# A graph-attention layer on one core: a new fixed order of every engine's stages

## The chip, the core and the metric

The kernel runs on one core of a Trainium2 chip. The metric is the device time of one execution in microseconds (us), lower is better. The kernel is written for the engines directly: PE (TensorE, matrix multiply and transpose), DVE (VectorE), ACT (ScalarE), POOL (GpSimd, which here issues the indirect DMAs) and SP (which issues the plain DMAs). Each engine has a program of its own and takes its instructions strictly in order; a wait on a semaphore holds up everything behind it on that engine.

## What is computed

x is 16 batches of 1024 rows by 256; `adj` is one 1024 x 1024 graph for all of them; H = 512, O = 256. Cut to what matters:

```python
def _gat(inp, adj_mask, W, a):
    h = inp @ W
    f1, f2 = h @ a[:F_, 0], h @ a[F_:, 0]
    e = leaky_relu(f1[:, :, None] + f2[:, None, :], 0.2)
    if adj_mask is not None:
        e = where(adj_mask[None] > 0, e, -9e15)
    return elu(einsum('bij,bjf->bif', softmax(e, axis=2), h))

out = relu(x @ mlp1_w + mlp1_b)
residual = out
out = _gat(relu(out), None, W_fc, a_fc)          # attention of all rows to all rows
out = elu(out) + residual
out = relu(out @ mlp2_w + mlp2_b)
residual = out
out = _gat(relu(out), adj, W_hand, a_hand)       # attention within the graph
out = relu(elu(out) + residual)
return layernorm(x + out)
```

## The kernel before, in words

A batch has NT = 8 tiles of 128 rows, or NQ = 4 quarters of 256. Names are functions of the engines' programs, called with a batch and a tile (or quarter, or half).

- `mlp1(b, q, h)` (PE, L338), evacuated by `o1_evac` (ACT L999, DVE L618); `o1_high` (ACT L1009) and `o1_low` (DVE L609) split the result in two parts, and `proj1(b, t, a)` (PE, L320 to L322, three products for the two parts) multiplies by W_fc; `h1_evac` and `h1_evac_b` (ACT L1017, L1025) write it to `rows`.
- The first attention has no mask, and so needs no 1024 x 1024 matrix. exp(leaky_relu(f1+f2)) is one product where f1+f2 > 0 and another elsewhere. The rows are therefore sorted by f2, running sums are made from both sides, and each row i reads two of these sums at the place where f2 passes -f1. `f2_spread` (PE L364), `f2_copy` (ACT L1032), `rank` (DVE L656, L659) with `below` (PE L377) and `places` (L673) find each row's place; `sign` (ACT L1049) and `starts` (DVE) the place that each row reads. `columns`, `all_max` (POOL L1289, once a batch), `shifts` and `factors` give the scale. `scatter` (POOL L1300) writes the rows in sorted order to DRAM, `load_sorted` (SP) brings them back.
- `v_parts`, `u_low` (DVE), `u_high` (ACT), `sums_v`, `sums_u` (PE L384, L385), `v_evac`, `u_evac` (ACT L1077, L1069) and `store_v`, `store_u` (SP) make the running sums within a tile of 128 and store them in `sums`. `load_totals` (SP) brings the tiles' totals back, `carry` (PE L417) adds them up over tiles, `carry_evac` (ACT L1084) and `store_carry` (SP) put them in `carries`.
- `gather(b, t)` (POOL L1313) reads 128 rows of `sums` into one of SG = 4 buffers of `got`; `gather_carry(b, t)` (POOL L1324) reads 128 rows of `carries` and adds them to the same buffer by an accumulating DMA, so it waits until the gather has landed. Each moves 128 rows of 1032 numbers. Then `gather_sum` (DVE L720, and `rz` L723), `exp1` (ACT L1095, L1098, L1100), `elu1` (DVE L733), `g_transpose` (PE L428), `g_sum` (DVE L743), `g_high` (ACT L1108), `g_low` (DVE L609), and `mlp2` (PE, L320 to L322) with `o2_evac`.
- The second attention is a full masked softmax: `proj2` (PE L460), `h2_evac`, `g2_scaled`, `g2_spread` (L469), `g2_copy`, and for each tile `logits` (DVE L771, L774), `attend` (ACT L1143), two `p_transpose` (PE L484), two `p_copy` (ACT L1151, DVE L783), `agg` (PE L494, L497), `heads`, `exp2` (ACT L1160), `elu2` (DVE L798, L801), then `norm_in` (DVE L810), `rstd` (POOL L1332), `norm_out` (L822). `load_res` (SP) loads x into `vb`, in which the result is made, and `store_out` stores it.

The order of all this is written out by hand. Every engine has a function `body(i)`, run for i from -4 to 15, which calls its stages for batch i+4 (`mlp1` of its first quarters), i+3 (first attention up to the carries), i+2 (from the gathers to `g2_copy`) and i+1 (second attention). A call for a batch that isn't there does nothing. The change touches only these five lists.

Three things tie the stages together beyond the data itself. One SBUF tile, `share`, holds by turns `e1b` and `q1b` (the ELU of the first attention), `gfb` (its transposed sum), `f2row`, and `stag` (the running sums on their way to DRAM):

```python
stag = share[:, 0:4 * R].rearrange("p (w s n) -> p w s n", w=2, s=2)
f2row = share[:, 4 * R:4 * R + N]
e1b = share[:, 0:2 * H].rearrange("p (s n) -> p s n", s=2)
q1b = share[:, 2 * H:4 * H].rearrange("p (s n) -> p s n", s=2)
gfb = share[:, 4 * R:4 * R + N].rearrange("p (k n) -> p k n", k=KH)
```

A gather reuses its buffer after four tiles (`w.wait_ge(S["q1"], n - SG + 1)`, `q1` being counted by `elu1`). And the eight PSUM banks are fixed: `p_transpose` has one bank, so its second half waits for the copy of the first.

Of the kernel before, what the change touches and what calls it, by code (L numbers as in the profile page):

```python
# [35 lines left out]
def gnn_layer_kernel(nc, xT, x, adj, adjT, w1, b1, w2, b2, wf, af, wh, ah, keep_dram, out):  # L36
# [24 lines left out]
    with ExitStack() as ctx:  # L61
# [129 lines left out]
        def _(sp):  # L191
# [63 lines left out]
            def body(i):  # L255
                store_carry(i + 2)
# [3 lines left out]
                load_res(i + 1, 1)  # L260
                load_x(i + 4, 0)
                load_x(i + 4, 1)
                store_out(i + 1, 0)
                load_x(i + 4, 2)
                load_res(i + 1, 2)
# [6 lines left out]
                load_sorted(i + 3, 5)  # L272
                store_out(i + 1, 1)
                load_sorted(i + 3, 3)
                load_sorted(i + 3, 4)
                store_v(i + 3, 0)
                store_u(i + 3, 0)
                store_v(i + 3, 1)
                store_u(i + 3, 1)
                store_v(i + 3, 2)  # L280
                load_res(i + 1, 3)
# [7 lines left out]
                store_v(i + 3, 6)  # L289
                store_u(i + 3, 6)  # L290
                store_v(i + 3, 7)
                store_u(i + 3, 7)
                load_totals(i + 3)

# [21 lines left out]
        def _(pe):  # L316
# [184 lines left out]
            def body(i):  # L501
                mlp1(i + 3, 2, 0)
                mlp1(i + 3, 2, 1)
                p_transpose(i + 1, 0, 0)
                proj1(i + 3, 2, 0)
                p_transpose(i + 1, 0, 1)
# [4 lines left out]
                agg(i + 1, 0)  # L511
                p_transpose(i + 1, 2, 0)
                proj1(i + 3, 3, 1)
                mlp1(i + 3, 3, 0)
                p_transpose(i + 1, 2, 1)
                mlp1(i + 3, 3, 1)
                g_transpose(i + 2, 0)
                agg(i + 1, 1)
                g_transpose(i + 2, 1)
                proj1(i + 3, 4, 0)  # L520
                g_transpose(i + 2, 2)
                p_transpose(i + 1, 3, 0)
# [12 lines left out]
                g_transpose(i + 2, 5)
                proj1(i + 3, 7, 0)
                agg(i + 1, 3)
                g_transpose(i + 2, 6)
                proj1(i + 3, 7, 1)
                g_transpose(i + 2, 7)  # L540
                mlp2(i + 2, 1)
# [9 lines left out]
                mlp1(i + 4, 0, 1)  # L551
                below(i + 3, 4)
                below(i + 3, 5)
                p_transpose(i + 1, 5, 1)
                below(i + 3, 6)
                below(i + 3, 7)
                mlp1(i + 4, 1, 0)
                p_transpose(i + 1, 6, 0)
                agg(i + 1, 5)
                p_transpose(i + 1, 6, 1)  # L560
                mlp1(i + 4, 1, 1)
# [3 lines left out]
                mlp2(i + 2, 3)  # L565
                agg(i + 1, 7)
                proj1(i + 4, 0, 0)
                proj1(i + 4, 0, 1)
                sums_v(i + 3, 0)
                sums_u(i + 3, 0)  # L570
                proj2(i + 2, 0)
                sums_v(i + 3, 1)
                sums_u(i + 3, 1)
                proj2(i + 2, 1)
                sums_v(i + 3, 2)
                sums_u(i + 3, 2)
# [12 lines left out]
                sums_u(i + 3, 6)
                proj2(i + 2, 7)  # L590
# [10 lines left out]
            for i in range(-4, B):  # L601
                body(i)
# [386 lines left out]
        def _(act):  # L989
# [288 lines left out]
            for i in range(-4, B):  # L1278
                body(i)
# [144 lines left out]
```

## Time and profile before

| what | value |
|---|---|
| median of 3 runs | 2346.69 us (2346.48 to 2352.01) |
| the profiled execution | 2354.34 us, its span 2352.6 us |
| busy: PE, DVE, ACT, POOL | 1944.4, 1574.5, 1449.3, 585.9 us |
| mean granted clock of PE | 0.905 |
| data moved by DMA | 332.29 MB |

The span is the time from the first to the last instruction in the profile. Busy times are per engine and overlap. A busy PE is not a PE at its peak: its matmuls are pipelined, and the granted clock says at what share of full speed it ran. "Landing" is the time from the issue of a DMA to its last byte.

### The profile page before, as it was taken

The page shows a single profiled execution, that of the slowest core. Times are in us where ns is not written, and L with a number is a line of the kernel's source. Part 1 is how long each engine was busy: PE and PEld are TensorE (multiplying, and loading weights), DVE is VectorE, ACT ScalarE, POOL GpSimd, SP SyncE. Part 2 cuts the span into 40 slices and gives each one's busy share as a digit, 9 for nine tenths or more (in the row PEclk, how much of TensorE's full clock was granted, in tenths as well). Part 3 has the DMA queues.
Part 4 walks back from the last instruction along what each step waited for, and adds up shares of the span by engine and source line. Part 5 has one row for each costly group of instructions (what it writes and reads, how often), then busy time and mean ns, then how long its engine had stood idle before and what let it go on. Part 6 is the DMA issues. An engine that isn't in the chain of part 4 may idle for free.

```text
span 2352.6 us, 36943 instructions
## 1 busy us (share of the span) xinstructions
PE 1944.4 (83%) x11968; PEld 1717.9 (73%) x11968; DVE 1574.5 (67%) x3498; ACT 1449.3 (62%) x2689; POOL 585.9 (25%) x573
## 2 busy tenths in 40 slices
PE   4676989798988989898898979989897988877675
PEld 4665878777877878787787778778787877776554
DVE  4434767675866767586677758677775867776655
ACT  1545766575766657576666657666665766765543
POOL 0132222223222222323222222322223232222200
PEclk8777989998989989899999999999998999988788
DMA  4363637356363745636273564637266463726510
GB/s 148 122 164 117 183 85 219 87 200 144 131 169 79 222 90 203 141 131 179 86 218 78 205 140 149 163 88 227 64 206 139 158 160 99 203 69 202 117 36 28
DMA packets 142836, 332.29 MB, mean 141 GB/s; under 512 B 16147, under 2 KB 33299, under 8 KB 142645
## 3 DMA queue, kind: packets, MB, share of 16 engines
q0 software_dynamic: 47104, 169.11, 28.8%
q1 hardware_dynamic: 95540, 160.82, 20.3%
q8 instruction: 98, 1.61, 0.3%
q14 instruction: 94, 0.76, 0.1%
HBM read 210.51 MB, written 119.35 MB: 140 GB/s over the span
## 4 chain that ended last, share of the span: by engine, by line
DMA 39%; PE 19%; DVE 13%; issue 12%; ACT 9%; POOL 6%; SPq 1%; POOLq 1%; ACTq 0%; DVEq 0%
DMA got<-sums,idx 21%; POOL got L1324 6%; DMA got<-carries,idx 5%; PE pair L497 5%; DMA carries<-share 4%; DMA sums<-share 4%; PE pair L338 2%; PE pair L460 2%; ACT signs L1049 2%; DVE xm L771 2%; PE pair L417 2%; DVE xb L609 1%; DMA vb<-in_x 1%; PE pair L384 1%; PE pair L320 1%
## 5 line engine op out<-in xcount | busy, mean ns | idle before, releaser
L497 PE MATMUL pair<-h,pt 128*128 128x256 f32 x2048 | 484.0, 390 | 0.0
L497 PEld LDWEIGHTS pair<-h,pt 128*128 128x128 f32 x2048 | 393.6, 198 | 54.0
L1324 POOL DMA_INDIRECT got<-carries,idx x128 | 218.1, 1704 | 604.7 <-DMA got<-sums,idx 329.9
L320 PE MATMUL pair<-wfh,o1h 128*128 128x258 f32 x1024 | 325.1, 317 | 40.2 <-issue 23.9
L720 DVE SCALAR_TENSOR_TENSOR got<-got,bc 128x516 f32<-128x516 f32 x128 | 96.8, 756 | 366.8 <-DMA got<-carries,idx 366.6
L1095 ACT ACTIVATE share<-got,one,rz 128x512 f32<-128x512 f32 x128 | 104.1, 814 | 362.5 <-DVE rz L723 362.5
L322 PE MATMUL pair<-wfh,o1l 128*128 128x258 f32 x1024 | 307.0, 300 | 0.0
L321 PE MATMUL pair<-wfl,o1h 128*128 128x258 f32 x1024 | 306.7, 300 | 0.0
L338 PE MATMUL pair<-xf,w1f 128*128 128x256 f32 x1024 | 290.0, 438 | 18.7 <-DMA xf<-in_xT 12.4
L338 PEld LDWEIGHTS pair<-xf,w1f 128*128 128x128 f32 x1024 | 217.6, 221 | 61.8 <-issue 28.6
L320 PEld LDWEIGHTS pair<-wfh,o1h 128*128 128x128 f32 x1024 | 211.2, 206 | 45.1 <-issue 44.2
L484 PE MATMUL pair<-ident,xm 128*128 128x128 f32 x1024 | 169.3, 291 | 85.4 <-ACT pt L1151 60.5
L321 PEld LDWEIGHTS pair<-wfl,o1h 128*128 128x128 f32 x1024 | 212.8, 208 | 0.5
L322 PEld LDWEIGHTS pair<-wfh,o1l 128*128 128x128 f32 x1024 | 212.4, 207 | 0.0
L484 PEld LDWEIGHTS pair<-ident,xm 128*128 128x128 f32 x1024 | 125.2, 148 | 117.4 <-ACT pt L1151 74.7
L771 DVE SCALAR_TENSOR_TENSOR xm<-g2row,g1s 128x1024 f32<-128x1024 f32 x128 | 163.9, 1281 | 38.5 <-ACT g2row L1136 38.2
L428 PE MATMUL pair<-ident,share 128*128 128x128 f32 x512 | 96.2, 320 | 112.2 <-DVE share L733 112.2
L1300 POOL DMA_INDIRECT sorted_rows<-rows,idx x128 | 145.5, 1137 | 173.2 <-DVE idx L673 139.2
L1313 POOL DMA_INDIRECT got<-sums,idx x128 | 141.1, 1102 | 145.8 <-DMA sums<-share 111.6
L1143 ACT ACTIVATE xm<-xm,mn 128x1024 f32<-128x1024 f32 x128 | 146.1, 1141 | 37.2 <-DVE mn L774 37.2
L428 PEld LDWEIGHTS pair<-ident,share 128*128 128x128 f32 x512 | 70.3, 163 | 131.9 <-DVE share L733 127.6
L774 DVE CUSTOM_DVE_ANT_0 xm<-xm,noD 128x1024 f32<-128x1024 f32 x128 | 156.9, 1226 | 4.4
(134 smaller groups left out, 4482.1 us busy)
## 6 DMA issues: line engine op xcount, KB each, us to landing
sums<-share SPq DMA_DIRECT2D x256, 258.0 KB, 2.3
rows<-sorted_rows SPq DMA_DIRECT2D x128, 258.0 KB, 4.5
xf<-in_xT SPq DMA_DIRECT2D x64, 256.0 KB, 4.9
vb<-in_x SPq DMA_DIRECT2D x64, 256.0 KB, 3.8
out<-vb SPq DMA_DIRECT2D x64, 256.0 KB, 3.3
sorted_rows<-rows,idx POOLq DMA_INDIRECT x128, 3.8
got<-sums,idx POOLq DMA_INDIRECT x128, 5.7
got<-carries,idx POOLq DMA_INDIRECT x128, 6.4
```

What stands on the lines that cost most here:

```text
L320: nc.tensor.matmul(dst, ah_, bh_, start=start, stop=False)
L321: nc.tensor.matmul(dst, ah_, bl_, start=False, stop=False)
L322: return nc.tensor.matmul(dst, al_, bh_, start=False, stop=stop)
L338: mm = nc.tensor.matmul(bank[h][:, (m % 2) * Q:(m % 2 + 1) * Q], w1f[:, k, c], xf[:, q % 2, k, :], start=k == 0, stop=k == KF - 1)
L428: mm = nc.tensor.transpose(bank[2 + t % 2][:, m * P:(m + 1) * P], q1b[:, t % 2, m * P:(m + 1) * P], ident[:, :])
L484: mm = nc.tensor.transpose(bank[6][:, c * P:(c + 1) * P], xm[:, t % 2, n * P:(n + 1) * P], ident[:, :])
L497: mm = nc.tensor.matmul(bank[7][:, 0:O], pt[:, s, (c % 4) * P:(c % 4 + 1) * P], h2[:, c, 0:O], start=c == 0, stop=c == NT - 1)
L771: dve.scalar_tensor_tensor(y, g2row[:, 0, :], g1s[:, t:t + 1], g2row[:, 1, :], ALU.add, ALU.min)\
L774: dve.tensor_tensor_reduce(y, y, noD[:, t, :], GROW, 3e38, ALU.add, ALU.min, mn[:, t:t + 1])\
L1143: act.activation(a, a, ACT.Exp, bias=mn[:, c], scale=-1.0, accum_out=zs[:, t, 0:1]).then_inc(S["p_exp"], 1)
L1300: pool.indirect_dma_start(rows_d, bass.IndirectOffsetOnAxis(ap=idx1[:, t:t + 1], axis=0), rows[:, t, :], None).then_inc(S[f"st_row{t}"], 16)
L1324: pool.indirect_dma_start(got[:, n % SG, :], None, tab_c, bass.IndirectOffsetOnAxis(ap=idx3[:, 2, t:t + 1], axis=0), compute_op=ALU.add)\
```

## The change

All five `body` lists are written in another order, and some calls move over the boundary between two bodies with their batch index raised by one. No stage itself, no tile, no buffer and no wait is edited. The diff, cut to the places that the prediction speaks of (PE from the carry to `rank`, DVE around the gathers, ACT around carry and `exp1`, POOL whole):

```diff
@@ sync: body @@
             def body(i):
-                store_carry(i + 2)
                 store_out(i, 2)
                 load_res(i + 1, 0)
                 store_out(i, 3)
                 load_res(i + 1, 1)
...
                 load_sorted(i + 3, 0)
-                load_sorted(i + 3, 7)
                 load_sorted(i + 3, 1)
-                load_sorted(i + 3, 6)
-                load_x(i + 4, 3)
                 load_sorted(i + 3, 2)
...
                 load_totals(i + 3)
+                store_carry(i + 3)
@@ tensor: body @@
             def body(i):
-                mlp1(i + 3, 2, 0)
-                mlp1(i + 3, 2, 1)
-                p_transpose(i + 1, 0, 0)
-                proj1(i + 3, 2, 0)
-                p_transpose(i + 1, 0, 1)
...
                 f2_spread(i + 3)
                 mlp2(i + 2, 2)
-                agg(i + 1, 4)
+                agg(i + 1, 5)
                 below(i + 3, 0)
-                p_transpose(i + 1, 5, 0)
                 below(i + 3, 1)
...
                 proj1(i + 4, 1, 1)
+                mlp1(i + 4, 2, 0)
+                mlp1(i + 4, 2, 1)
                 carry(i + 3)
+                p_transpose(i + 2, 0, 0)
+                proj1(i + 4, 2, 0)
+                p_transpose(i + 2, 0, 1)
@@ vector: body @@
+                elu2(i + 1, 0)
+                norm_in(i + 1, 0)
                 gather_sum(i + 2, 0)
...
                 g2_scaled(i + 2)
...
+                logits(i + 2, 0)
+                logits(i + 2, 1)
+                o1_evac(i + 4, 2)
                 norm_out(i + 1, 2)
@@ scalar: body @@
+                exp1(i + 2, 4)
+                exp1(i + 2, 5)
+                exp2(i + 1, 3)
+                h1_evac(i + 3, 7)
+                p_copy(i + 1, 5)
                 exp1(i + 2, 6)
...
                 g2_copy(i + 2)
+                h1_evac_b(i + 4, 1)
+                o1_evac(i + 4, 2)
+                attend(i + 2, 0)
+                carry_evac(i + 3)
+                p_copy(i + 2, 0)
@@ gpsimd: body @@
             def body(i):
-                gather(i + 2, 1)
-                gather(i + 2, 2)
+                rstd(i, 3)
                 gather_carry(i + 2, 0)
                 gather_carry(i + 2, 1)
-                gather(i + 2, 3)
                 gather_carry(i + 2, 2)
                 gather_carry(i + 2, 3)
                 gather(i + 2, 4)
+                gather(i + 2, 5)
+                gather(i + 2, 6)
                 gather_carry(i + 2, 4)
-                gather(i + 2, 5)
+                gather(i + 2, 7)
                 gather_carry(i + 2, 5)
-                gather(i + 2, 6)
                 gather_carry(i + 2, 6)
-                gather(i + 2, 7)
+                rstd(i + 1, 0)
                 gather_carry(i + 2, 7)
                 all_max(i + 3)
-                rstd(i + 1, 0)
+                rstd(i + 1, 1)
...
                 scatter(i + 3, 7)
-                rstd(i + 1, 1)
                 rstd(i + 1, 2)
-                rstd(i + 1, 3)
                 gather(i + 3, 0)
+                gather(i + 3, 1)
+                gather(i + 3, 2)
+                gather(i + 3, 3)
```

How instructions stand on POOL between one batch's scatter and the next `all_max` (L1313 are gathers of `sums`, L1324 of `carries`, L1332 and L1334 are `rstd`). Before:

```order
L1300 DMA sorted_rows<-rows,idx 1024x516 x8
L1332 TENSOR_TENSOR rst<-bmv,epsc 128x2
L1334 TENSOR_TENSOR rsd<-rst,powh 128x2
...
L1313 DMA got<-sums,idx 128x1032 x3
L1324 DMA got<-carries,idx 128x1032 x2
L1313 DMA got<-sums,idx 128x1032
L1324 DMA got<-carries,idx 128x1032 x2
L1313 DMA got<-sums,idx 128x1032
L1324 DMA got<-carries,idx 128x1032
L1313 DMA got<-sums,idx 128x1032
L1324 DMA got<-carries,idx 128x1032
```

and with the change:

```order
L1300 DMA sorted_rows<-rows,idx 1024x516 x8
L1332 TENSOR_TENSOR rst<-bmv,epsc 128x2
L1334 TENSOR_TENSOR rsd<-rst,powh 128x2
L1313 DMA got<-sums,idx 128x1032 x4
L1332 TENSOR_TENSOR rst<-bmv,epsc 128x2
L1334 TENSOR_TENSOR rsd<-rst,powh 128x2
L1324 DMA got<-carries,idx 128x1032 x4
L1313 DMA got<-sums,idx 128x1032 x3
L1324 DMA got<-carries,idx 128x1032
L1313 DMA got<-sums,idx 128x1032
L1324 DMA got<-carries,idx 128x1032 x2
```

From tile 4 on, one gather stood between two carries; now three gathers stand ahead of carry 4.

On PE around the carry of a batch (L469 is `g2_spread`, L338 `mlp1`, L417 `carry`, L484 `p_transpose`; `proj1` left out). Before:

```order
L469 MATMUL pair<-ident,gs 128x128 x8
...
L417 MATMUL pair<-share,others 17x258 x4
L338 MATMUL pair<-xf,w1f 128x256 x8
L484 MATMUL pair<-ident,xm 128x128 x4
```

and with the change:

```order
L469 MATMUL pair<-ident,gs 128x128 x8
...
L338 MATMUL pair<-xf,w1f 128x256 x8
L417 MATMUL pair<-share,others 17x258 x4
L484 MATMUL pair<-ident,xm 128x128 x4
```

Two `mlp1` blocks of the next batch, which stood behind the carry, now stand ahead of it.

On DVE ahead of the first `gather_sum` of a batch (L720; L771 and L774 are `logits`, L783 `p_copy`, L798 and L801 `elu2`, L810 to L814 `norm_in`). Before:

```order
L783 COPY pt<-pair 128x512
L609 TENSOR_TENSOR o1l<-o1f,o1h 128x1024
L720 SCALAR_TENSOR_TENSOR got<-got,bc 128x516
L723 RECIPROCAL rz<-got 128x2
L771 SCALAR_TENSOR_TENSOR xm<-g2row,g1s 128x1024
```

and with the change:

```order
L774 ISA mn 128x1
L798 SCALAR_TENSOR_TENSOR qb<-pair,rz,eb 128x256
L801 SCALAR_TENSOR_TENSOR qb<-qb,pair 128x256
L810 SCALAR_TENSOR_TENSOR vb<-qb,vb 128x256
L812 BN_STATS bst<-vb 128x6
L814 BN_AGGR bmv<-bst 128x2
L720 SCALAR_TENSOR_TENSOR got<-got,bc 128x516
```

The second attention's `elu2(0)` and `norm_in(0)` now stand ahead of the first gathered tile.

## Rows read from the trace of the kernel before

**Rows 1.** The page, busy time and share of the span by engine

```profile
PE 1944.4 (83%) x11968; PEld 1717.9 (73%) x11968; DVE 1574.5 (67%) x3498; ACT 1449.3 (62%) x2689; POOL 585.9 (25%) x573
```

**Rows 2.** The page, the chain that ended last, by line

```profile
DMA got<-sums,idx 21%; POOL got L1324 6%; DMA got<-carries,idx 5%; PE pair L497 5%; DMA carries<-share 4%; DMA sums<-share 4%; PE pair L338 2%; PE pair L460 2%; ACT signs L1049 2%; DVE xm L771 2%; PE pair L417 2%; DVE xb L609 1%; DMA vb<-in_x 1%; PE pair L384 1%; PE pair L320 1%
```

**Rows 3.** One line's instructions (L1289): ns min/median/max, first and last start

```profile
L1289 POOL PARTITION_ALL_REDUCE fall<-fmx x16: 348/447/458, 74.9 to 2097.2; - x16
```

**Rows 4.** Stages of one period; the first line names the columns

```profile
core 0: us, PE busy (x) PEld busy (x) DVE busy (x) ACT busy (x) POOL busy (x), PEclk, DMA share, GB/s
1014.70:1050.00 35.30, 33.37 (x221) 28.77 (x221) 28.97 (x81) 27.52 (x53) 12.53 (x14) 1.00 0.47 154
1084.00:1097.00 13.00, 10.95 (x66) 9.43 (x64) 7.42 (x14) 7.87 (x14) 5.21 (x5) 1.00 0.94 207
1014.70:1150.20 135.50, 118.44 (x753) 104.90 (x753) 96.70 (x215) 90.00 (x168) 36.18 (x35) 0.94 0.53 150
...
1066.00:1146.00 80.00, 65.20 (x393) 57.14 (x391) 48.38 (x86) 46.32 (x82) 22.21 (x16) 0.89 0.54 131
```

**Rows 5.** The chain from 1075 to 1140: start us, us, what

```profile
1084.92 9.39 DMA got<-sums,idx
...
1124.03 5.58 DMA got<-sums,idx
```

**Rows 6.** Who waited for whom: us in total, times, longest us

```profile
ACT share L1095 <- DVE rz L723: 362.5, 111, 8.3
POOL got L1324 <- DMA got<-sums,idx: 329.9, 56, 8.5
```

**Rows 7.** Timeline, first carry gather and `f2_copy`: start us, us, engine, line, [idle before <-releaser]

```profile
1081.15 1.60 POOL L1324 DMA_INDIRECT got<-carries,idx  x1 [7.81 <-DMA carries<-share]
...
1150.42 1.03 ACT L1032 ACTIVATE share<-pair 128x1024 f32<-128x1024 f32 x1 [1.29 <-DVE xb L609]
```

**Rows 8.** Timeline behind the first carry; median landings; landing range of `got`

```profile
1088.40 0.75 DVE L720 SCALAR_TENSOR_TENSOR got<-got,bc 128x516 f32<-128x516 f32 x1 [1.61 <-DMA got<-carries,idx]
...
1091.53 0.55 ACT L1160 ACTIVATE eb<-pair,one,rz 128x256 f32<-128x256 f32 x1
...
got<-sums,idx POOLq DMA_INDIRECT x128, 5.7
got<-carries,idx POOLq DMA_INDIRECT x128, 6.4
...
DMA to landing us min/median/max: 4.3/6.0/12.3
```

**Rows 9.** The chain, PE's pieces at the full clock: start us, us, what

```profile
1020.39 1.83 PE pair L338 x8
...
1043.18 3.46 PE pair L497 x16
...
1170.48 0.44 PE pair L484 x4
```

**Rows 10.** Timeline of PE, one period: columns as in rows 7

```profile
1011.96 0.36 PE L320 MATMUL pair<-xb,w2h 128*128 128x256 f32 x1
...
1046.29 0.47 PE L320 MATMUL pair<-wfh,o1h 128*128 128x258 f32 x1
...
1049.36 0.28 PE L384 MATMUL pair<-xb,m_ge 128*128 128x258 f32 x1
...
1069.88 2.85 PE L417 MATMUL pair<-share,others 8*17 8x258 f32 x8 [1.95 <-DMA share<-sums]
1072.66 6.12 PE L338 MATMUL pair<-xf,w1f 128*128 128x256 f32 x16
...
1099.09 0.44 PE L494 MATMUL pair<-ident,o2f 128*128 128x128 f32 x2 [2.66 <-DVE qb L801]
...
1129.63 1.12 PE L428 MATMUL pair<-ident,share 128*128 128x128 f32 x4 [1.73 <-DVE share L733]
...
1146.33 1.06 PE L364 MATMUL pair<-ident,fc 128*128 128x128 f32 x8 [2.04 <-DVE fc L633]
```

**Rows 11.** Timeline of SP's queue, two steps behind the carry's store

```profile
1074.60 0.45 SPq L253 DMA_DIRECT2D out<-vb  x1
1081.07 0.36 SPq L247 DMA_DIRECT2D vb<-in_x  x1
```

More of the change, by code:

```diff
@@ L550, in body @@
                 below(i + 3, 3)
-                mlp1(i + 4, 0, 1)
+                p_transpose(i + 1, 6, 0)
                 below(i + 3, 4)
                 below(i + 3, 5)
-                p_transpose(i + 1, 5, 1)
+                p_transpose(i + 1, 6, 1)
                 below(i + 3, 6)
                 below(i + 3, 7)
[L557 to L561, printed above, removed]
+                mlp2(i + 2, 3)
+                mlp1(i + 4, 0, 1)
                 p_transpose(i + 1, 7, 0)
@@ L839, in body @@
                 gather_sum(i + 2, 2)
-                elu2(i + 1, 0)
-                p_copy(i + 1, 2)
+                gather_sum(i + 2, 3)
                 elu1(i + 2, 1)
-                gather_sum(i + 2, 3)
+                g_sum(i + 2, 0)
+                heads(i + 1, 2)
+                o1_evac(i + 3, 3)
                 elu1(i + 2, 2)
-                g_sum(i + 2, 0)
-                o1_evac(i + 3, 3)
+                g_sum(i + 2, 1)
+                elu2(i + 1, 1)
                 logits(i + 1, 4)
-                g_sum(i + 2, 1)
@@ L849, in body @@
                 elu1(i + 2, 3)
-                norm_in(i + 1, 0)
-                elu2(i + 1, 1)
-                o1_low(i + 3, 3)
-                gather_sum(i + 2, 4)
                 p_copy(i + 1, 3)
                 g_low(i + 2, 0)
+                o1_low(i + 3, 3)
                 norm_in(i + 1, 1)
-                heads(i + 1, 2)
+                elu2(i + 1, 2)
+                logits(i + 1, 5)
+                g_sum(i + 2, 2)
+                g_sum(i + 2, 3)
+                heads(i + 1, 3)
@@ L858, in body @@
+                gather_sum(i + 2, 4)
+                p_copy(i + 1, 4)
+                g_low(i + 2, 1)
                 gather_sum(i + 2, 5)
-                g_sum(i + 2, 2)
                 elu1(i + 2, 4)
-                g_sum(i + 2, 3)
-                elu2(i + 1, 2)
+                norm_in(i + 1, 2)
                 gather_sum(i + 2, 6)
+                heads(i + 1, 4)
                 elu1(i + 2, 5)
-                g_low(i + 2, 1)
+                g_sum(i + 2, 4)
+                elu2(i + 1, 3)
@@ L866, in body @@
+                g_sum(i + 2, 5)
                 gather_sum(i + 2, 7)
-                g_sum(i + 2, 4)
-                heads(i + 1, 3)
+                logits(i + 1, 6)
+                columns(i + 3)
                 elu1(i + 2, 6)
-                g_sum(i + 2, 5)
+                g_low(i + 2, 2)
                 elu1(i + 2, 7)
-                p_copy(i + 1, 4)
-                g_low(i + 2, 2)
-                logits(i + 1, 5)
-                elu2(i + 1, 3)
+                norm_out(i + 1, 0)
@@ L876, in body @@
                 g_sum(i + 2, 6)
-                columns(i + 3)
-                norm_in(i + 1, 2)
                 g_sum(i + 2, 7)
+                p_copy(i + 1, 5)
+                elu2(i + 1, 4)
+                g_low(i + 2, 3)
                 norm_in(i + 1, 3)
-                shifts(i + 3)
-                g_low(i + 2, 3)
-                heads(i + 1, 4)
-                logits(i + 1, 6)
                 rank(i + 3, 0)
                 rank(i + 3, 1)
+                shifts(i + 3)
                 rank(i + 3, 2)
@@ L1194, in body @@
                 attend(i + 1, 4)
[L1195 to L1196 removed]
                 exp2(i + 1, 2)
                 p_copy(i + 1, 4)
[L1199 to L1200 removed]
                 h1_evac_b(i + 3, 5)
                 h1_evac(i + 3, 6)
+                attend(i + 1, 5)
+                g_high(i + 2, 1)
+                h1_evac_b(i + 3, 6)
+                exp1(i + 2, 4)
+                exp1(i + 2, 5)
+                exp2(i + 1, 3)
@@ L1203, in body @@
+                h1_evac(i + 3, 7)
+                p_copy(i + 1, 5)
                 exp1(i + 2, 6)
-                h1_evac_b(i + 3, 6)
+                h1_evac_b(i + 3, 7)
+                g_high(i + 2, 2)
                 exp1(i + 2, 7)
-                h1_evac(i + 3, 7)
-                g_high(i + 2, 2)
-                exp2(i + 1, 3)
-                h1_evac_b(i + 3, 7)
                 o2_evac(i + 2, 0)
-                attend(i + 1, 5)
+                exp2(i + 1, 4)
                 g_high(i + 2, 3)
+                o2_evac(i + 2, 1)
```

193 lines of the change are left out of this document (92 added, 101 removed).

## The prediction

> **What bounds the kernel now.** I read the busy line and the chain first. No engine is full: PE is busy 83% of the span, DVE 67%, ACT 62% [rows 1]. The largest item of the chain that ended last is a DMA, the gathers of `sums`, 21% [rows 2]. The kernel is periodic: `all_max` runs once a batch, 16 times from 74.9 to 2097.2 us, so a batch costs 2022.3/15 = 134.8 us, with 74.9 us ahead of these periods and 255.4 behind [rows 3]. I then read one period in stages [rows 4]. From 1014.7 to 1050 PE is nearly full (33.4 of 35.3 us) at a granted clock of 1.00; from 1066 to 1146 it is busy 65.2 of 80 us at 0.89. The slack is there, and there the gathers run.
>
> The chain in that stage shows why: gather of tile t, wait for its landing, carry of tile t, only then the gather of t+1. Five such gathers run from 1084.92 to 1124.03, 9.8 us apart [rows 5]. Over the run GpSimd waits 329.9 us for landed sums before a carry, and ACT 362.5 for `rz`, which comes out of the gathered rows [rows 6]. Two batches can't overlap here, since `share` holds `q1b` and `gfb` of one batch and `f2row` and `stag` of the next. A period is thus stage A, from the first carry gather (1081.15) to `f2_copy` (1150.42), 69.3 us, and stage B, the rest: rank, scatter, sums, totals, carry, up to the next first carry gather [rows 7].
>
> **The gather chain in the new order.** No instruction is added or removed. Gathers 0 to 3 go out together, then carries 0 to 3, then gathers 4, 5, 6 ahead of carry 4. There are still four buffers, so gather n waits for `elu1(n-4)`. From the first carry gather, `gather_sum(0)` starts after 7.25 us (1088.40), and ACT's three steps for tile 0 are over at 1091.53, 10.4 [rows 7, 8]; with `elu1` it is 11.3. Tiles 1 to 3 have landed behind it and pass at ACT's 2.3 each, with one `exp2` (1.5) between: `elu1(3)` at about 20. Gather 7 costs 1 us of POOL and 5.7 to landing, carry 7 0.5, 1.6 and 6.4 [rows 8]: 35.2. Sum, exponentials and `elu1`: 39.5; transpose, `g_sum`, `g_high`, `g_low`: 44 us, where it is 69.3.
>
> **But PE is next.** At the full clock a `mlp1` block takes 1.83, an `agg` 3.46 and two transposes of 0.11, a `p_transpose` (and a `g_transpose`, four alike) 0.44 [rows 9]. Twenty-four matmuls of `proj1` run from 1046.29 to 1049.36: 1.53 a block of twelve, and I take 3.07 for `mlp2` with its 24 of nearly the same width [rows 10]. Between carry matmul and `f2_spread` the old order has 4 `mlp1`, 12 `proj1`, 10 `p_transpose`, 4 `agg`, 8 `g_transpose` and 2 `mlp2`: 7.3+18.4+4.4+14.7+3.5+6.1 = 54.4 us of work in 1072.66 to 1146.33, 73.7 [rows 10]. So 19.3 are lost. The new order has two `mlp1` fewer (they went ahead of the carry), one `agg` and two `p_transpose` more: 55.3.
> - Of the loss, some comes from no gather, as the 2.66 before `agg` for DVE's `qb` [rows 10]; I keep 5 of it and add 2 for new waits: `exp1(6)` now stands behind `exp2(3)`, so behind `agg(3)`, and `gather_sum(0)` behind `elu2(0)` and `norm_in(0)`. The lower end keeps 3 us of loss in all, the upper 15.
> - The waits for `elu1` and `fc` (1.73, 2.04) and the half-speed columns behind such gaps go: the first 16 matmuls of `mlp1` there take 6.12 us, after PE had idled 1.95 and run slow through the carry, where 3.66 is their time at the full clock [rows 9, 10].
> So 55.3+7 = 62.3: **-11.4 us a period** (ends -15.4 and -3.4). To `f2_copy`, the old 77.8 become 66.4. The gather chain needs 8.5 (carry matmul to first carry gather) + 44 = 52.5 and has some 14 us of slack.
>
> On the clock, the Trainium skill (TensorE: Matmul & The Clock Gate, "HAM oscillation — how this bites in real kernels") says that idle gaps of PE leave the matmuls behind them at half rate. By that rule each wait removed gives back more than itself, and the end of 3 us is the likelier one, a period of 120. The trace agrees in kind, with 6.12 against 3.66.
>
> **Stage B.** From behind `f2_spread` (1011.96) to the first matmul of the sums (1049.36) are 37.4 us, 35.8 of them PE's work by the same prices. Now there are one `agg`, two `p_transpose` and one `proj1` less, and three `proj2` (four matmuls each, 0.9) more: -3.4. Against it, `below(0)` comes behind `agg(5)`, and ranks 2 to 7 on DVE wait for it, some 2 us. I take -1.5, nearer to PE's work since PE is the full engine here (ends -3.4 and +2). The sums go at ACT's pace as before: 0. In front of the carry stand two `mlp1` more, 3.7 us, where PE idled 1.95 [rows 10]: +1.7 (ends 0 and +4, if they run at half rate); ACT's `carry_evac` now comes behind `attend(0)`, ready before the later carry: 0. Sum of B: +0.2. SP's new order (eight `load_sorted` in a row, `load_x(2)` and `(3)` behind) lies under PE's full stage and costs nothing; without that cover a late load would cost its landing, bounded by a gather's 5.7.
>
> **Sum.** 15 periods x (-11.4+0.2) = -168. Batch 15's gathers lie behind the last period, where PE has less to do: from first carry gather to last `gather_sum` the chain is 1081.15 to about 1136.4 (12.4 behind the last gather's start) [rows 5, 7], 55; the new order needs 36.5: -18, of which I count 15. Total -183. The profiled execution took 2354.3 us (span 2352.6): 2171. The median of the runs is 7.6 below it, so about **2163 us**, a period of 123.6. PE's work in a period is some 113 us, so nothing goes below 2352.6 - 15x21.8 - 18, about 2010.
>
> **Rivals.**
> 1. *The new order meshes better* (3 us lost in A, B at -3.4+1.7): -17 a period, 2060 to 2100. For: the slack of the gather chain. Against: DVE is busy 96.7 and ACT 90.0 of 135.5 us [rows 4]; in 117 us that is 83% and 77%, each in a fixed order.
> 2. *Other waits take the place* (15 lost in A, B at +2 or more): -4 to -1 a period, 2270 to 2320. For: every engine runs in order, and this order has new crossings at `exp2(3)`, `below(0)` and the carry.
> 3. *The transfers share what there is.* From 1084 to 1097 the DMA engines are busy 0.94, and the gather at 1084.92 lands after 9.39 us, not 5.6 [rows 4, 5]. If each overlapped gather and carry takes that, the 52.5 become 61: still inside PE's 66.4. With the longest landing, 12.3 [rows 8], it is 71: a gain of 7 a period, 2235. The Trainium skill (DMA: Bandwidth & Descriptors, "Issuing engines are not separate DMA queues") says that all DMAs run on the same 16 engines and interleave; by it, issuing ahead brings no bandwidth, which speaks for this rival. Against it: the DMA share from 1066 to 1146 is 0.54, 43 us of work in a stage of over 60 [rows 4].
> 4. *Slower.* On DVE `gather_sum(0)` now stands behind `norm_in(0)`, which needs the store of `vb` and then its load; these start behind `store_carry`, the load at 1081.07, when the store has landed after 6.4 us [rows 11]. With both some 2 us later and 6.4 each, `norm_in(0)` is ready at about 89, in time for the first carry's landing. With 12.3 each it is 101, `elu1(0)` comes at 106, PE stands 12 us at `g_transpose(0)`, and stage A ends where it does now; each us more is a loss. At 14 each, with four gathers and the carry's store beside them, +3 a period: 2395.
> That the order isn't followed can't be: queues and engines take instructions as written.
>
> **How the numbers follow.** Forecast (period 119 to 128) 0.56; rival 1 0.13; rival 2 0.14; rival 3 0.10; rival 4 0.05; effects that cancel 0.02. A measurement of this kernel tells 0.3%, 7 us. Faster 0.56+0.13+0.14+0.10 = 0.93, same 0.02, slower 0.05. The range takes the forecast's own (2095 to 2230) and the near part of rivals 1, 2 and 3: 2085 to 2280.
>
> **What would show it.** In the new profile: a period near 124; GpSimd's wait for `got<-sums` far below 329.9 (under 100), ACT's for `rz` near 150; gathers 4, 5, 6 some 3 us apart; granted clock up from 0.905 to 0.94 or more; PE at 88% or above; the carry matmul some 2 us later behind the sums. If PE loses above 12 us in stage A, rival 2 is right; if landings are near 12 us and DVE still waits for carries, rival 3; if `norm_in(0)` waits for `vb`, rival 4. The prediction is wrong if stage B grows by more than 4 us or the period stays above 129.

## The result, and the profile after

The changed kernel takes 2078.79 us (median of 4 runs, 2076.38 to 2083.41) against 2349.35 for the kernel before on the same chip: a ratio of 0.8844, 95% interval 0.8812 to 0.8876. A second measurement on another occasion gave 0.8814 (0.8785 to 0.8844), from three of its four executions: the fourth took 3657.11 us, in the slow state, and is left out of the ratio. It is faster, as forecast, but by 11.6% where 7.9% was named; the time lies 6 us below the range of 2085 to 2280.

The page of the kernel after, busy time by engine, answers to [rows 1]; its chain by engine and by line to [rows 2]:

```profile
span 2076.2 us, 36947 instructions
PE 1847.4 (89%) x11968; PEld 1650.5 (79%) x11968; DVE 1573.2 (76%) x3498; ACT 1454.7 (70%) x2689; POOL 583.5 (28%) x573
...
PE 56%; DMA 17%; issue 11%; DVE 7%; ACT 5%; POOL 3%; SPq 1%; POOLq 0%; ACTq 0%; DVEq 0%
PE pair L497 16%; DMA got<-carries,idx 9%; PE pair L338 6%; PE pair L320 6%; PE pair L322 6%; PE pair L321 6%; DMA sums<-share 4%; PE pair L460 3%; POOL got L1324 3%; PE pair L484 2%; PE pair L428 2%; PE pair L384 2%; PE pair L417 2%; ACT share L1077 1%; PE pair L385 1%
```

DVE, ACT and POOL do what they did; PE's busy time fell by 97 us with the same instructions, because more of them ran at the full clock: in the clock records the stretches at half rate (1.2 GHz) add up to 447.7 us before and 191.2 after, and the mean granted clock rose from 0.905 to 0.954. The gathers of `sums` have left the chain, but for one of 4.60 us at its start (152.67). One line's instructions of the kernel after, `all_max`, against [rows 3]:

```profile
L1289 POOL PARTITION_ALL_REDUCE fall<-fmx x16: 380/773/791, 69.8 to 1841.3; - x16
```

A period is (1841.3-69.8)/15 = 118.1 us, was 134.8. Of the 276.4 us that the span lost, 250.8 are in the 15 periods, 5.1 ahead of them and 20.5 behind (234.9 for 255.4).

The stages of one period of the kernel after, from carry matmul to `f2_spread`, on to the first matmul of the sums, on to the next carry, and (984 to 997) where most gathers are in flight; columns as in [rows 4]:

```profile
952.00:1012.80 60.80, 57.65 (x389) 52.62 (x389) 50.72 (x98) 44.58 (x79) 24.87 (x22) 0.97 0.69 159
1013.50:1045.80 32.30, 31.52 (x213) 27.66 (x211) 26.68 (x86) 25.96 (x52) 10.00 (x12) 1.00 0.51 170
1045.80:1068.10 22.30, 21.70 (x145) 19.77 (x144) 18.88 (x33) 19.35 (x39) 1.10 (x1) 1.00 0.63 229
984.00:997.00 13.00, 13.00 (x100) 12.51 (x99) 12.76 (x23) 8.50 (x16) 10.55 (x8) 1.00 0.93 207
```

PE is full in the last two stages and busy 57.7 of 60.8 us in the first; the clock there is 0.97. GpSimd's timeline of one batch of the kernel after shows the new spacing:

```profile
1079.76 1.64 POOL L1324 DMA_INDIRECT got<-carries,idx  x1 [6.34 <-DMA carries<-share]
...
1093.61 0.98 POOL L1313 DMA_INDIRECT got<-sums,idx  x1 [6.64 <-DVE share L733]
1098.62 0.96 POOL L1313 DMA_INDIRECT got<-sums,idx  x1 [4.03 <-DVE share L733]
1102.09 1.51 POOL L1313 DMA_INDIRECT got<-sums,idx  x1 [2.51 <-issue]
1103.90 1.58 POOL L1324 DMA_INDIRECT got<-carries,idx  x1 [0.30 <-issue]
1105.79 1.51 POOL L1313 DMA_INDIRECT got<-sums,idx  x1 [0.30 <-issue]
```

Gathers 4 to 7 go out within 12.2 us, and what the first two wait for is `elu1` (L733), which frees their buffer, no longer a landing. The waits of the kernel after, against [rows 6]:

```profile
DVE got L720 <- DMA got<-carries,idx: 150.1, 74, 11.5
...
ACT xm L1143 <- DVE mn L774: 94.6, 64, 3.0
PE pair L428 <- DVE share L733: 92.3, 36, 9.4
ACT share L1095 <- DVE rz L723: 87.9, 64, 7.9
```

GpSimd's wait for landed sums fell from 329.9 us to 5.8; ACT's for `rz` fell from 362.5 to 87.9. The DMAs of the kernel after, KB each and median us to landing, against [rows 8]:

```profile
got<-sums,idx POOLq DMA_INDIRECT x128, 6.1
got<-carries,idx POOLq DMA_INDIRECT x128, 9.1
```

The trace has the carries' landings for tiles 2, 3, 6 and 7 only. Their means in periods 3 to 13 are 9.6, 10.2, 8.5 and 7.4 us; before they were 10.6, 6.2, 5.9 and 6.2, since the first three carries went out together then too. So the overlapped ones of tiles 3, 6 and 7 land later, as if they shared the engines. The first carry's landing did not change (8.0 us before, 8.0 in the second measurement of the change). What became later ahead of it is the store of the carries: 8.9 us from its issue to the first carry gather, for 7.2.

To compare stages fairly I took the start times of carry (L417), `f2_spread` (L364), first sums (L384) and first carry gather (L1324) of every batch from the timelines, and their means over periods 3 to 13, in us (these periods are up to 2 us longer than the mean over all 15; the table's differences below 0.3 us are no finding):

| kernel | ratio to before | carry to `f2_spread` | to sums | to next carry | period | carry to first carry gather |
|---|---|---|---|---|---|---|
| before | 1 | 76.4 | 38.4 | 21.6 | 136.4 | 10.6 |
| the change | 0.8844 | 62.3 | 33.3 | 23.2 | 118.8 | 12.0 |
| the change again | 0.8814 | 62.6 | 33.1 | 23.0 | 118.7 | 11.9 |
| gathers only | 0.9164 | 64.9 | 37.4 | 21.2 | 123.6 | 12.0 |
| serial gathers | 0.953 | 71.6 | 35.4 | 23.1 | 130.1 | 9.7 |
| carry first | 0.8859 | 63.7 | 33.1 | 22.7 | 119.5 | 12.1 |
| filler before | 0.9959 | 76.4 | 38.5 | 21.5 | 136.3 | 10.6 |
| agg(4) back | 0.9313 | 62.7 | 41.3 | 23.0 | 127.0 | 11.7 |
| below first | 0.9139 | 62.6 | 38.6 | 23.1 | 124.3 | 11.9 |
| two ahead | 0.9066 | 65.8 | 33.1 | 23.2 | 122.1 | 9.1 |
| three ahead | 0.8866 | 63.6 | 33.1 | 23.5 | 120.1 | 9.7 |
| hole filled | 0.8983 | 64.6 | 33.4 | 23.0 | 121.0 | 12.1 |
| filled less | 0.8949 | 64.4 | 33.1 | 23.5 | 121.0 | 11.8 |

In what follows the third column is called stage A, with the carry itself, and the fourth stage B. Of the 14.1 us that stage A lost, 8.2 are waits of PE (12.7 before, 4.5 after) and 5.9 are busy time, although PE has about 0.9 us more work there by the prediction's prices. That comes from the clock: PE was at half rate for 18.9 us of this stage in a period before and for 4.3 after. So close to half of stage A's gain is columns that no longer run slow behind waits.

### The profile page after: what moved, and what is told of

The parts are those of the page before. It is cut to its first block, busy times and chain, and to the rows that moved or that the text cites. A ratio compares the mean times of both kernels' runs of the same rounds, so it can differ in the third digit from the quotient of the medians.

```text
span 2076.2 us, 36947 instructions
## 1 busy us (share of the span) xinstructions
PE 1847.4 (89%) x11968; PEld 1650.5 (79%) x11968; DVE 1573.2 (76%) x3498; ACT 1454.7 (70%) x2689; POOL 583.5 (28%) x573
## 3 DMA queue, kind: packets, MB, share of 16 engines
q0 software_dynamic: 47104, 169.11, 33.3%
## 4 chain that ended last, share of the span: by engine, by line
PE 56%; DMA 17%; issue 11%; DVE 7%; ACT 5%; POOL 3%; SPq 1%; POOLq 0%; ACTq 0%; DVEq 0%
PE pair L497 16%; DMA got<-carries,idx 9%; PE pair L338 6%; PE pair L320 6%; PE pair L322 6%; PE pair L321 6%; DMA sums<-share 4%; PE pair L460 3%; POOL got L1324 3%; PE pair L484 2%; PE pair L428 2%; PE pair L384 2%; PE pair L417 2%; ACT share L1077 1%; PE pair L385 1%
## 5 line engine op out<-in xcount | busy, mean ns | idle before, releaser
L497 PE MATMUL pair<-h,pt 128*128 128x256 f32 x2048 | 472.1, 384 | 0.0
L1313 POOL DMA_INDIRECT got<-sums,idx x128 | 148.3, 1159 | 681.7 <-DMA sums<-share 464.2
L320 PE MATMUL pair<-wfh,o1h 128*128 128x258 f32 x1024 | 313.5, 306 | 22.7 <-DVE o1l L609 22.5
L321 PE MATMUL pair<-wfl,o1h 128*128 128x258 f32 x1024 | 293.2, 286 | 0.0
L322 PE MATMUL pair<-wfh,o1l 128*128 128x258 f32 x1024 | 293.0, 286 | 0.0
L338 PE MATMUL pair<-xf,w1f 128*128 128x256 f32 x1024 | 266.5, 411 | 16.4 <-DMA xf<-in_xT 12.4
L1324 POOL DMA_INDIRECT got<-carries,idx x128 | 227.3, 1776 | 159.2 <-DMA carries<-share 122.0
L338 PEld LDWEIGHTS pair<-xf,w1f 128*128 128x128 f32 x1024 | 205.9, 209 | 47.7 <-issue 19.5
L320 PEld LDWEIGHTS pair<-wfh,o1h 128*128 128x128 f32 x1024 | 198.0, 193 | 25.7 <-DVE o1l L609 23.9
L720 DVE SCALAR_TENSOR_TENSOR got<-got,bc 128x516 f32<-128x516 f32 x128 | 95.9, 749 | 150.1 <-DMA got<-carries,idx 150.1
L321 PEld LDWEIGHTS pair<-wfl,o1h 128*128 128x128 f32 x1024 | 199.0, 194 | 0.9
L322 PEld LDWEIGHTS pair<-wfh,o1l 128*128 128x128 f32 x1024 | 198.1, 193 | 0.0
L484 PE MATMUL pair<-ident,xm 128*128 128x128 f32 x1024 | 166.6, 288 | 24.0 <-ACT pt L1151 14.0
L771 DVE SCALAR_TENSOR_TENSOR xm<-g2row,g1s 128x1024 f32<-128x1024 f32 x128 | 164.1, 1282 | 21.7 <-ACT g2row L1136 21.7
L1300 POOL DMA_INDIRECT sorted_rows<-rows,idx x128 | 129.7, 1013 | 174.7 <-DVE idx L673 140.6
L1095 ACT ACTIVATE share<-got,one,rz 128x512 f32<-128x512 f32 x128 | 103.7, 810 | 90.3 <-DVE rz L723 87.9
L428 PE MATMUL pair<-ident,share 128*128 128x128 f32 x512 | 83.6, 294 | 92.5 <-DVE share L733 92.3
L774 DVE CUSTOM_DVE_ANT_0 xm<-xm,noD 128x1024 f32<-128x1024 f32 x128 | 156.9, 1226 | 4.4
L484 PEld LDWEIGHTS pair<-ident,xm 128*128 128x128 f32 x1024 | 124.4, 147 | 42.5 <-issue 20.2
L320 PE MATMUL pair<-xb,w2h 128*128 128x256 f32 x512 | 151.1, 295 | 0.0
```

The source lines that it names most:

```text
L320: nc.tensor.matmul(dst, ah_, bh_, start=start, stop=False)
L321: nc.tensor.matmul(dst, ah_, bl_, start=False, stop=False)
L322: return nc.tensor.matmul(dst, al_, bh_, start=False, stop=stop)
L338: mm = nc.tensor.matmul(bank[h][:, (m % 2) * Q:(m % 2 + 1) * Q], w1f[:, k, c], xf[:, q % 2, k, :], start=k == 0, stop=k == KF - 1)
L484: mm = nc.tensor.transpose(bank[6][:, c * P:(c + 1) * P], xm[:, t % 2, n * P:(n + 1) * P], ident[:, :])
L497: mm = nc.tensor.matmul(bank[7][:, 0:O], pt[:, s, (c % 4) * P:(c % 4 + 1) * P], h2[:, c, 0:O], start=c == 0, stop=c == NT - 1)
```

## The experiments

### Which part of the change it was: gathers only, and all but the gathers

The kernel before with GpSimd's list alone changed:

```diff
                 gather(i + 2, 1)
                 gather(i + 2, 2)
+                gather(i + 2, 3)
                 gather_carry(i + 2, 0)
                 gather_carry(i + 2, 1)
-                gather(i + 2, 3)
                 gather_carry(i + 2, 2)
                 gather_carry(i + 2, 3)
                 gather(i + 2, 4)
+                gather(i + 2, 5)
+                gather(i + 2, 6)
                 gather_carry(i + 2, 4)
-                gather(i + 2, 5)
+                gather(i + 2, 7)
                 gather_carry(i + 2, 5)
-                gather(i + 2, 6)
                 gather_carry(i + 2, 6)
-                gather(i + 2, 7)
                 gather_carry(i + 2, 7)
```

> The old order on every engine, only GpSimd's gathers moved ahead of their carries (four, then 4, 5, 6 ahead of carry 4). If the serial gathers alone made stage A long, about 10 us a period go: near 2200 us, GpSimd's wait for landed sums under 100. If the gain needs DVE's, ACT's and PE's orders as well, since these take tiles 4 to 7 at the old places, under 3 us a period go: 2300 to 2345.

Measured: 2156.91 us, ratio 0.9164 (0.9137 to 0.9192), period 3 to 13 down 12.8 us. This is the first theory's side, and more than it said. And the reverse, the changed kernel with the gathers one by one as before (gather 3 behind two carries, each of 4 to 7 just ahead of its own carry):

> The new order on every engine, only the gathers again one by one between the carries. If the gathers ahead are the cause, stage A (first carry gather to f2_copy) goes from 54 back to about 69 us and the time to 2270 to 2310. If the other engines' orders carried the gain, it stays below 2130.

Measured: 2246.78 us, ratio 0.953 (0.9509 to 0.955), between the two expectations (2270 to 2310, and below 2130). First carry gather to `f2_copy` went from 54.1 back to 65.5 us. So the gathers ahead are the larger part (-8.4% alone) and the other engines' orders a smaller one of their own (-4.7% alone); the product 0.873 is a little better than the 0.8844 of both, so about 1% is gained by either and only once (that last step is arithmetic on the ratios, not a run). Their places differ, as the table shows: the gathers shorten the stage behind the carry (76.4 to 64.9) and leave the stage behind `f2_spread` nearly alone (38.4 to 37.4); that one only falls with the orders.

The waits of the run with gathers only, where tiles come early but PE's old order stands:

```profile
PE pair L484 <- ACT pt L1151: 88.6, 38, 8.1
...
POOL got L1324 <- DMA got<-sums,idx: 32.2, 18, 3.5
```

and of the run with serial gathers:

```profile
POOL got L1324 <- DMA got<-sums,idx: 298.5, 56, 7.6
...
PE pair L428 <- DVE share L733: 215.0, 79, 8.7
```

In the first PE waits for the second attention's copies (L1151). In the second it waits for `elu1`: in periods 3 to 13, 6.9 us a period at tiles 0 and 1 and 5.0 at tiles 5 to 7, where the changed kernel has 4.4 at tiles 0 and 1 and nothing later.

### The carry and the two mlp1 blocks

The changed kernel with `carry` ahead of `mlp1(i + 4, 2, 0)` and `(2, 1)` on PE, and `carry_evac` ahead of `h1_evac_b`, `o1_evac` and `attend(0)` on ACT.

> The changed kernel with the carry (PE and ACT) again ahead of the two mlp1 blocks. If PE is what bounds stage A, the idle of 2 us before the carry and the slow clock behind it come back, +2.5 to +4 us a period: 2115 to 2140. If the gather chain bounds it, the earlier carry is worth 1.5 to 3 us a period: 2035 to 2055.

Measured: 2088.59 us, ratio 0.8859 (0.8841 to 0.8878), which can't be told from the change's 0.8844 with certainty: neither theory's number. The traced period is 0.7 us longer: the carry starts only 0.5 us earlier behind the sums, and stage A is 1.4 us longer. The trace shows why it is so little either way. Without the two blocks PE waits 2.7 us a period before the carry, where the changed kernel has almost no wait; behind it the carry takes 2.9 us for 1.9 and the sixteen matmuls of `mlp1` 6.0 (mean) for 3.6; but they fill PE's wait for `elu1`, which falls from 4.5 to 0.9 us. The +1.7 that the prediction put on this place was right against the kernel before (measured +1.6, 21.6 to 23.2).

### Whether an idle gap costs clock: a filler before the carry

```diff
-                w.wait_ge(S["ld_t"], 32 * b + 32)
                 w.wait_ge(S["u_out"], NT * b + NT)
                 w.wait_ge(S["v_out"], NT * b + NT)
+                for _ in range(4):
+                    nc.tensor.matmul(pair[1][:, 0, 0:2 * P], ident[:, :], whf[:, 0, 0:2 * P], start=True, stop=True)
+                w.wait_ge(S["ld_t"], 32 * b + 32)
```

> The kernel before with four extra matmuls (their result is overwritten) in the idle time before the carry. If the gap is what halves the clock, the carry takes 1.9 in place of 2.85 us and the sixteen mlp1 matmuls 3.7 in place of 6.1; since the gather chain bounds that stage only the carry's part shows, -1 us a period, 2330 to 2345. If the clock follows something else, both durations stay and the time is 2349 or a little above.

Measured: 2349.68 us, ratio 0.9959 (0.994 to 0.9977). The time itself lies above the first theory's 2330 to 2345; but the kernel before took 2355.73 beside it, and the ratio lies within that theory's. PE's timeline of this kernel (L415 is the filler, L419 the carry), against the last carry of [rows 10]:

```profile
1064.57 1.89 PE L415 MATMUL pair<-whf,ident 128*128 128x256 f32 x8
1066.70 1.91 PE L419 MATMUL pair<-share,others 8*17 8x258 f32 x8 [0.25 <-DMA share<-sums]
1068.55 3.72 PE L338 MATMUL pair<-xf,w1f 128*128 128x256 f32 x16
```

The `mlp1` pair takes 3.72 us in 14 of 15 batches (mean 3.8), in place of a mean of 5.5 (12 of 15 above 5.4), and the carry 1.9 for 2.3, from eight more matmul instructions. So here the half rate is caused by the gap. The stage behind it is not shorter, 76.4 us as before: PE's waits in it grew from 12.7 to 14.6, because PE was not the bound there. The expected 1 us a period is not in the trace either (136.3 for 136.4), so where the 0.4% comes from is not shown. The filler took the half-rate time in stage A only from 18.9 to 15.8 us a period, so it says little of what the clock gave in the change, where it fell to 4.3. The Trainium skill (TensorE: Matmul & The Clock Gate, "HAM oscillation — how this bites in real kernels") says that matmuls behind a wait of PE start at the lower clock; this run agrees, with 6.12 us behind an idle of 1.95 and 3.72 behind one of 0.25.

### Where stage B's 5 us came from: agg(4) back, below first

The changed kernel with `agg(4)` moved back over `f2_spread` into the place of `agg(5)`, and `agg(5)` behind the `below` group, `exp2(4)` and `elu2(4)` going with it:

```diff
                 p_transpose(i + 1, 5, 1)
-                agg(i + 1, 4)
...
                 mlp2(i + 2, 2)
-                agg(i + 1, 5)
+                agg(i + 1, 4)
                 below(i + 3, 0)
...
                 below(i + 3, 7)
+                agg(i + 1, 5)
                 mlp2(i + 2, 3)
```

> The changed kernel with agg(4) again behind f2_spread (and agg(5) behind the below group), exp2(4) and elu2(4) moved along on ACT and DVE. If stage B is as long as PE's work in it, f2_spread to sums grows from 33.3 by 3.7 to 37 us. If PE is what bounds stage A too, A gives the 3.7 back and the time stays at 2079 to 2090. If the gather chain bounds A, it doesn't, and the time is 2115 to 2140.

Measured: 2193.24 us, ratio 0.9313 (0.9266 to 0.9361): worse than any expectation. Stage A stays at 62.7 us although PE has 3.7 less to do in it; PE's wait before `g_transpose` only grew (from 4.5 to 7.7 us a period in the same batches). So stage A is not bound by PE's work in the changed kernel; `agg(4)` had been fitted into its waits at no cost. Stage B grew by 8.1, of which 3.7 are the block and 1.7 more waits of PE (for `elu2` and copies). The remaining 2.6 fit the clock: PE was at half rate for 6.2 us of this stage in a period, for 0.3 in the changed kernel.

> The changed kernel with below(0) and below(1) ahead of agg(5). If ranks waiting for below behind agg(5) cost the 2 us that the prediction put on them, 2 us a period go: about 2050. If stage B is PE's work from end to end, the order of the two changes nothing: 2072 to 2086.

The edit: `below(0)` and `below(1)` stand ahead of `agg(5)`. Measured: 2149.06 us, ratio 0.9139 (0.9085 to 0.9194): 3.3% worse than the change, against both theories. PE's timeline of this kernel:

```profile
1051.29 0.35 PE L377 MATMUL pair<-ones,above 128*128 128x1 bf16 x8 [2.41 <-DVE above L659]
1052.50 0.33 PE L377 MATMUL pair<-ones,above 128*128 128x1 bf16 x7 [0.85 <-DVE above L659]
...
1052.94 5.31 PE L497 MATMUL pair<-h,pt 128*128 128x256 f32 x16
```

and DVE's:

```profile
1060.21 0.35 DVE L656 SCALAR_TENSOR_TENSOR above<-share,fc,m_lt 128x128 bf16<-128x128 f32 x1 [5.50 <-PE pair L377]
```

PE is through `mlp2(2)` before DVE has finished `rank(0)`, since `f2row` comes only after `g_low(3)` and `f2_copy`. It waits 2.41 and 0.85 us; then `agg(5)` stands between `below(1)` and `below(2)` and runs slow behind these waits, 5.31 us for 3.62, and now DVE waits 5.50. Over periods 3 to 13 PE's waits in stage B are 4.2 us a period, for 0.8 in the changed kernel. In the changed kernel `agg(5)` lies just in that lag. PE's timeline of the kernel after, same place:

```profile
1016.61 3.62 PE L497 MATMUL pair<-h,pt 128*128 128x256 f32 x16
1020.07 0.52 PE L377 MATMUL pair<-ones,above 128*128 128x1 bf16 x15
```

and DVE's timeline, the starts of ranks 1 and 2 (L644 is the last instruction of `shifts`):

```profile
1018.82 0.34 DVE L656 SCALAR_TENSOR_TENSOR above<-share,fc,m_lt 128x128 bf16<-128x128 f32 x1
...
1020.16 0.22 DVE L644 TENSOR_SCALAR sc<-fc,fall 128x8 f32<-128x8 f32 x1
1020.51 0.35 DVE L656 SCALAR_TENSOR_TENSOR above<-share,fc,m_lt 128x128 bf16<-128x128 f32 x1
```

Rank 1 starts at 1018.82 and takes 1.3 us, `shifts` follows until 1020.38, and rank 2, which needs `below(0)`, starts at 1020.51. So `agg(5)` holds up DVE by no more than 0.13 us here, and PE goes from `agg(5)` to `below` without a wait.

### How many gathers ahead: two, three, four

Gathers 2 and 3 (or gather 3 alone) are put behind the first and second (the first) carry gather.

> The changed kernel with gathers 2 and 3 behind the first and second carry gather, so that two and not four gathers are in flight when the carries are stored. If the store of the carries shares the DMA engines with these gathers, the carry matmul to the first carry gather falls from 12.0 to about 9.7 us; where the gather chain sets PE's remaining wait the time goes to 2050 to 2065. If carries 2 and 3 become late instead, it is 2079 to 2110.

Measured: 2132.30 us, ratio 0.9066 (0.9022 to 0.9109). The carry store does land sooner, 9.1 for 12.0 us to the first carry gather, and yet stage A is 3.5 us longer: GpSimd's timeline shows carry 2 waiting for gather 2.

```profile
1105.86 0.98 POOL L1313 DMA_INDIRECT got<-sums,idx  x1 [0.30 <-issue]
1111.70 1.55 POOL L1324 DMA_INDIRECT got<-carries,idx  x1 [4.85 <-DMA got<-sums,idx]
```

What makes this dear is DVE's list, where `elu1(1)` stands behind `gather_sum(3)`. Measured from the carry, `gather_sum(3)` starts at 30.0 us for 28.4, `elu1(1)` ends at 31.6 for 30.0, and PE waits 3.9 us for it where it waited 0.4. Tile 0 came 1.2 us earlier (23.8 for 25.0), which wins back less.

> The changed kernel with gather 3 behind the first carry gather, so that three gathers and not four are in flight when the carries are stored. With two, the carry matmul to the first carry gather took 9.1 us in place of 12.0, but stage A was 3.5 us longer. If each gather in flight costs the store 1.4 us, it is 10.6 here. If the time lost with two came from carries 2 and 3 waiting for late gathers, gather 3 alone costs the half of it: 2095 to 2110. If the earlier first tile outweighs it, 2060 to 2075.

Measured: 2096.64 us, ratio 0.8866 (0.883 to 0.8901); as a ratio the expected "half of the cost" did not come (with two ahead it was 2.5%, here 0.3%), and it overlaps with the changed kernel. The first carry gather was at 9.7, not 10.6: the store's delay doesn't rise evenly with the gathers in flight; the fourth costs 2.2 us, the third 0.6. Counted from the store's issue it is 6.1, 6.7 and 8.9 us with two, three and four.

### The hole before g_transpose

The changed kernel still has PE waiting 4.5 us a period for `elu1`, 4.0 of it at tile 0. Both edits put work ahead of it (ACT's `h1_evac_b(3)` and `h1_evac(4)` go ahead of `exp1(0)`, DVE's `p_copy(2)` ahead of `gather_sum(0)`):

```diff
                 agg(i + 1, 1)
-                g_transpose(i + 2, 0)
                 p_transpose(i + 1, 3, 0)
                 mlp1(i + 3, 3, 1)
-                g_transpose(i + 2, 1)
                 proj1(i + 3, 5, 0)
+                g_transpose(i + 2, 0)
+                g_transpose(i + 2, 1)
```

> The changed kernel with p_transpose(3,0), mlp1(3,1) and proj1(5,0) ahead of g_transpose(0) on PE, h1_evac_b(3) and h1_evac(4) ahead of exp1(0) on ACT, p_copy(2) ahead of gather_sum(0) on DVE. If PE's 4.45 us a period before g_transpose are a hole that the first carry's landing leaves, 3.8 us of work fit in: stage A about 3.5 us shorter, 2025 to 2040. If the gather chain behind elu1(0) is the bound of stage A, the hole only moves to a later g_transpose: 2070 to 2085.

> As the run before, but proj1(5,0) left behind g_transpose(1). By the first theory 2.3 us of work fit in: 2045 to 2055. By the second 2070 to 2085.

Measured: 2113.11 us, ratio 0.8983 (0.8966 to 0.9), and 2106.37, ratio 0.8949 (0.8928 to 0.8971), with the change itself at 0.8814 beside them.

> The changed kernel as it is, on the same chip as the two before it, for their comparison: 2070 to 2090.

Measured: 2078.15 us (median of all four executions). Both edits lose, more than the second theory allowed. PE's timeline of the first of them:

```profile
1107.19 0.66 PE L428 MATMUL pair<-ident,share 128*128 128x128 f32 x4 [0.93 <-DVE share L733]
1112.20 1.12 PE L428 MATMUL pair<-ident,share 128*128 128x128 f32 x4 [4.35 <-DVE share L733]
```

The wait before tile 0 fell from 3.74 to 0.93, and 4.35 appeared before tile 1: `elu1(1)` comes 5 us behind `elu1(0)`, as it stands behind `gather_sum(3)` on DVE, and the blocks moved ahead had covered that. Over periods 3 to 13 the waits at tiles 0 and 1 go from 4.0 and 0.4 to 1.0 and 4.2. That is 0.8 us more, not the 2.3 that stage A grew; a new wait of 0.6 for `o1_evac` comes in, the half-rate time doubles (4.3 to 8.7 us a period), and `elu1` of tiles 6 and 7 comes 2.3 us later. Which of these sets the end of the stage is not shown. The kernel after, same place:

```profile
1092.87 1.12 PE L428 MATMUL pair<-ident,share 128*128 128x128 f32 x4 [3.74 <-DVE share L733]
1098.04 0.91 PE L428 MATMUL pair<-ident,share 128*128 128x128 f32 x4
```

None of the tried versions beats the changed kernel.

## Why the prediction was wrong in size

The direction and the two-part mechanism (the gathers cease to be the chain, PE takes over) were right; the size was not. The named total was -183 us against the measured -276 of the span. Of the 93 us between them, 83 are in the 15 periods (-11.2 named, -16.7 measured), most of it in two terms, stage B and stage A.

- **The reading of the bound** held. Serial gathers put back 11.4 of the 15.7 us that the stretch from the first carry gather to `f2_copy` lost.
- **Stage B, "I take -1.5".** This is the step that failed most: measured -5.1 (38.4 to 33.3). PE's work fell by the 3.4 that I had. But the +2 for `below(0)` behind `agg(5)` was a wrong reading of who is late: I compared `below` with ranks that I took to be running, while DVE can't start them before `f2_copy`. The run with `below` first shows that the block fills a lag and that without it 5 us a period are lost. Another 1.4 are waits of PE that went away (2.2 to 0.8 us a period), which I had priced at nothing.
- **"So 55.3+7": stage A.** Named -11.4 a period, measured -14.1 (76.4 to 62.3, both with the carry itself). Beside the carry (1.9) and its work (55.3) PE lost 5.1 us in place of 7, and the carry at the full clock gave 0.4 more; the other 0.4 is that the stage was a little longer on the mean before than in the period that I read. But the content was the reverse of what I wrote. The waits that I kept (`pt`, `qb`, `xm`) are gone from the changed kernel's stage A in every one of the eleven periods; the wait before `g_transpose`, which I had taken out, is the only one left, 4.5 us.
- **"Some 14 us of slack."** There was none where the chain starts. PE waits for `elu1` of tile 0 (4.0 us a period) and tile 1 (0.4), and for no later tile. From the start of the carry matmul, `elu1(0)` is over at 25.0 us, while the sum's 8.5 (which counts from the carry's end), 1.9 for the carry and 11.3 give 21.7. The slack was counted at the end of the chain, but PE reaches its first transpose before the first tile. Rival 3's condition came true in part: carries of tiles 3, 6 and 7 landed after 7.4 to 10.2 us for about 6, gathers of `sums` after 6.1 for 5.7, not after 9.39. Its price did not come, as no later tile was waited for.
- **The moved agg(4)** was counted as PE's work wherever it stood, +3.7 in A and -3.7 in B. In A it was free: with it back in B, A kept its length. Moving work from a stage that PE bounds to one where it waits is worth the whole block, and the sum had no term for that. How much of the 2.7 us missing in A this is stays open, since no run takes PE's work out of A without touching B.
- **The carry, +1.7:** measured +1.6. The run with the carry first shows that the place hardly matters here (0.7 us a period).
- **Head and tail:** 0 and -15 named, -5.1 and -20.5 measured. No run looks into these 10 us.
- **The rivals and the range.** Rival 1 (2060 to 2100) gave the right number, 17 us a period, with a chance of 0.13, in part by luck: it had -15.4 in A and -1.7 behind it, and the runs show -14.1 and -3.5. My reason against it, DVE and ACT each at about 80% in a fixed order, was no reason: at 82% and 76% of the period (96.8 and 90.5 of 118.8) they kept up. With that chance the low end should still not have been cut at 2085, inside its range. In rival 2 the sum is off: 15 us lost in A and +2 in B leave a gain of 1.4 us a period at most, not 4. Rival 4 didn't come: on SP's queue the load of `vb` went out 8.8 us behind the carry's store (mean; 7.1 before), later as it feared, but DVE's wait for `vb` fell from 26.1 to 5.6 us in all.

```profile
1071.16 0.69 SPq L239 DMA_DIRECT2D carries<-share  x1
1071.90 0.45 SPq L253 DMA_DIRECT2D out<-vb  x1
1079.66 0.35 SPq L247 DMA_DIRECT2D vb<-in_x  x1
```

## What to carry to other kernels

When a serial chain of transfers is opened up, ask for each stage whether PE or the chain bounds it afterwards, and reckon a block moved into a stage with waits as free and one moved out of a full stage at its whole price, until a run says otherwise. Look at the first thing that the waiting engine needs, not at the end of the chain: slack at the end says nothing of the first tile. A block that stands between a producer and a consumer on an in-order engine may be filling a lag: before calling it a delay, find when the other side can start at the earliest. In a tightly ordered kernel a local edit that closes one visible wait can open the next one: of the eight re-orderings tried on the changed kernel, six lost (1.5 to 8%) and two, the carry first and three gathers ahead, can't be told from it.

## What the runs showed of the hardware

Eight matmul instructions of filler (1.9 us) in a gap of 2 us made the next 16 matmuls 1.7 us shorter on average (5.5 to 3.8) and the carry 0.4 us, with no other change. Four gathers of 528 KB issued around a store of 68 KB made it late: 12.0 us from the carry matmul to the first carry gather, against 9.7 with three and 9.1 with two (8.9, 6.7 and 6.1 from the store's issue).
